# First feed-forward: VectorE subtracts the high part of the transposed x, in place of TensorE's subtraction and ScalarE's copy

**Profile.** One profiled execution on the slowest core, in us unless ns is written; L12 is line 12 of the kernel. 1 busy time (PEld: TensorE's weight loads), 2 busy tenths in 40 slices (PEclk: granted clock), 3 DMA queues, 4 the chain that ended last, 5 costly groups with the idle time before them and its releaser, 6 DMA issues.

```text
span 291.0 us, 3655 instructions; the slowest of 8 cores (288.1 to 291.0 us)
## 1 busy us (share of the span) xinstructions
PE 225.0 (77%) x1182; PEld 175.6 (60%) x1182; DVE 226.3 (78%) x483; ACT 142.6 (49%) x294; POOL 136.5 (47%) x155
## 2 busy tenths in 40 slices
PE   0038969699999568766796988999878996968785
PEld 0026647578888455642584544765667996656774
DVE  4789999988788988789979968689964476694581
ACT  2235656556655345677139562333453554633442
POOL 2475677568767515326352504565611053332540
PEclk9999998999999979997758897999989997998999
DMA  5997100000000000000000000000000000000001
GB/s 136 297 330 205 21 0 3 1 0 2 0 1 2 0 0 0 0 2 1 1 0 0 18 0 2 0 2 0 0 3 0 1 2 0 1 0 2 0 18 54
DMA packets 8050, 8.07 MB, mean 28 GB/s; under 512 B 2592, under 2 KB 7200, under 8 KB 8032
## 3 DMA queue, kind: packets, MB, share of 16 engines
q1 hardware_dynamic: 7216, 7.06, 8.5%
q10 hardware_dynamic: 816, 0.79, 0.9%
HBM read 7.19 MB, written 0.52 MB: 26 GB/s over the span
## 4 chain that ended last, share of the span: by engine, by line
DVE 43%; PE 23%; POOL 12%; issue 9%; ACT 9%; DMA 2%; SPq 0%; DVEq 0%; POOLq 0%; ACTq 0%
DVE xs_prefix L1146 4%; PE gu L295 4%; PE gu L297 4%; PE gu L296 4%; DVE xs_own L1146 4%; DMA X<-in_L_attn_x 2%; DVE h_room L639 2%; POOL hq L540 2%; DVE h_room L572 2%; POOL hq L543 2%; DVE stats L973 2%; POOL rstd L968 1%; PE hT_ps L302 1%; DVE w L398 1%; POOL m_xT L1316 1%
## 5 line engine op out<-in xcount | busy, mean ns | idle before, releaser
L295 PE MATMUL gu<-gu_hi,f_xT_hi 128*128 128x512 f32 (+1 forms) x72 | 30.8, 428 | 4.4 <-DVE h_room L639 2.6
L296 PE MATMUL gu<-gu_lo,f_xT_hi 128*128 128x512 f32 (+1 forms) x72 | 28.9, 402 | 0.0
L297 PE MATMUL gu<-gu_hi,f_xT_lo 128*128 128x512 f32 (+1 forms) x72 | 28.8, 400 | 0.0
L540 POOL TENSOR_TENSOR hq<-h_magic,h_room 128x704 f32<-128x704 bf16 (+1 forms) x12 | 18.0, 1497 | 22.2 <-DVE h_room L639 22.2
L526 POOL TENSOR_TENSOR xq<-x_magic,f_xn 128x256 f32<-128x256 bf16 x12 | 8.4, 704 | 23.8 <-DVE f_xn L631 23.8
L295 PE MATMUL xd<-dn_hi,hT_hi 128*128 128x256 f32 x60 | 18.6, 310 | 1.3 <-ACT hT_lo L714 0.7
L295 PEld LDWEIGHTS gu<-gu_hi,f_xT_hi 128*128 128x128 f32 x72 | 14.9, 206 | 7.5 <-DVE h_room L639 3.3
L302 PE MATMUL gu<-ident,wq 128*128 128x128 f32 x24 | 5.7, 385 | 16.9 <-POOL wq L413 15.5
L296 PE MATMUL xd<-dn_lo,hT_hi 128*128 128x256 f32 x60 | 17.2, 286 | 0.0
L1146 DVE SCALAR_TENSOR_TENSOR xs_own<-raw,taps,xs_own 128x512 f32<-128x512 f32 x15 | 15.4, 1041 | 2.1 <-ACT raw L1137 1.9
L297 PE MATMUL xd<-dn_hi,hT_lo 128*128 128x256 f32 x60 | 17.1, 285 | 0.0
(11 more groups left out here) (297 smaller groups left out, 800.2 us busy)
## 6 DMA issues: line engine op xcount, KB each, us to landing
in_raw<-in_L_attn_in_proj_w SPq DMA_DIRECT2D x1, 1160.0 KB, 15.1
fc_raw<-in_L_attn_fc_w SPq DMA_DIRECT2D x1, 1024.0 KB, 18.9
pj_raw<-in_L_attn_proj_w SPq DMA_DIRECT2D x1, 1024.0 KB, 20.6
X<-in_L_attn_x ACTq DMA_DIRECT2D x3, 256.0 KB, 14.8
w<-in_L_ffn_w_down SPq DMA_DIRECT2D x2, 352.0 KB, 9.0
out_raw<-in_L_attn_out_proj_w SPq DMA_DIRECT2D x1, 512.0 KB, 16.5
out_x<-X SPq DMA_DIRECT2D x4, 128.0 KB, 1.7
w<-in_L_ffn_w_gate SPq DMA_DIRECT2D x1, 384.0 KB, 4.0
```

Of the source, the lines that this page charges most:

```text
L295: pe.matmul(out, w_hi, m_hi, start=start, stop=False, skip_group_check=shared)
L296: pe.matmul(out, w_hi, m_lo, start=False, stop=False, skip_group_check=shared)
L297: return pe.matmul(out, w_lo, m_hi, start=False, stop=stop, skip_group_check=shared)
L540: pool.tensor_tensor(hq[:, odd, cols], h_magic[:, odd, cols], h[:, odd, cols], ALU.subtract)\
```

**Old kernel.**

| what | value |
|---|---|
| time, median of 3 runs | 294.71 us (293.46 to 294.92) |
| the profiled execution's own time | 292.75 us |
| its span on the slowest core (5) | 291.0 us |
| spans of all cores | 288.1 to 291.0 us |
| mean granted TensorE clock | 0.929 to 0.935 of full speed |
| busy on core 5: TensorE, VectorE | 225.0 us (77%), 226.3 us (78%) |
| busy on core 5: ScalarE, GpSimd | 142.6 us (49%), 136.5 us (47%) |
| chain that ended last | VectorE 43%, TensorE 23%, GpSimd 12%, ScalarE 9%, issue 9% |

**Task.**

```python
def _layernorm(x, axis=-1, eps=1e-05): ...
def fp4_quant_dequant(x):      # blocks of 16 along the last dimension
    scale = max(max|xb| / 6, 1e-12); xn = xb / scale
    return GRID[searchsorted(MID, |xn|)] * sign(xn) * scale
def fp4_linear(x, w):
    return einsum(fp4_quant_dequant(x), fp4_quant_dequant(w))
def ffn(x, w_gate, w_up, w_down):              # 256 -> 704 -> 256
    h = silu(fp4_linear(x, w_gate)) * fp4_linear(x, w_up)
    return fp4_linear(h, w_down)

x = x + 0.5 * ffn(_layernorm(x), ...)          # the first feed-forward
x = x + attn(_layernorm(x), ...)               # a Mamba2 block and a GELU MLP
x = x + 0.5 * ffn(_layernorm(x), ...)          # the second feed-forward
```

**Patch.** For the tiles 1 to 7 of the first feed-forward, VectorE computes the low part in one instruction, the bank minus the high part, between its scales and L610. TensorE's `subtract` into the bank and ScalarE's copy out of it are left out there. Tile 0 and the second feed-forward stay as they were.

```diff
+        def low_by_dve(n):
+            return 0 < n < TILES
...
         def ffn_dve(dve, k, first, end, base, others):
...
                 scales(dve, sch, largest[:, which], factor[:, which], scale[:, odd, which])
                 sch.close()
+
+            n = k + 1
+            if within(n) and low_by_dve(n):
+                dve.wait_ge(xhi_ready, n + 1)
+                dve.tensor_tensor(f_xT_lo[:, odd, :], xT_ps, f_xT_hi[:, odd, :].bitcast(F32), ALU.subtract).then_inc(xlo_ready, 1)
 
             if is_x:
                 xch.step(dve.scalar_tensor_tensor(blocks(f_xn[:, par], FP4_BLOCK), blocks(f_xn[:, par], FP4_BLOCK),
...
             def x_low():
-                if within(n) and n > 0:
-                    act.wait_ge(xrest_ready, n + 1)
+                if within(n) and n > 0 and not low_by_dve(n):
+                    act.wait_ge(xrest_ready, n + 2 - TILES)
                     act.activation(f_xT_lo[:, odd, :], xT_ps, ACT.Copy).then_inc(xlo_ready, 1)
...
             def rest_x():
-                if is_n:
+                if is_n and not low_by_dve(n):
                     pe.wait_ge(xhi_ready, n + 1)
                     subtract(pe, xT_ps, f_xT_hi[:, odd, :]).then_inc(xrest_ready, 1)
```

**After the run.** Change in run time: +0.55%.

| | before | after |
|---|---|---|
| time, median of all 22 runs each | 294.31 us (292.4 to 303.3) | 295.56 us (293.87 to 303.26) |
| ratio after to before | | 1.0055, 95% interval 1.0034 to 1.0075 |
| the profiled execution's own time, its span | 292.75 us, 291.0 us (core 5) | 297.1 us, 295.2 us (core 4) |
| busy on the slowest core: TensorE, VectorE, ScalarE, GpSimd | 225.0, 226.3, 142.6, 136.5 us | 225.8, 229.1, 140.2, 136.7 us |

The changed kernel is slower by 1.6 us by the ratio (1.0 to 2.2), 1.25 us by the medians.

What follows compares the result with a forecast made beforehand. It took the first feed-forward's chain to pass through all engines, with VectorE last in steps 0 to 2; +1.15, -0.25 and +0.38 summed to +1.3, taken as +1.1 us: 295.8 us, range 294.2 to 297.4.

Steps and rivals of the forecast that it cites:

- VectorE pays in the steps 0 to 2, 3 x 0.38 = 1.15 us: First feed-forward, steps 0 to 2: the chain runs on VectorE almost without a break, so all three subtractions are paid, +1.15 us.
- No wait for the high part: Ahead of VectorE's new subtraction: the high part should be there by then, so no wait was counted.
- The steps 3 to 5 give back 0.08 us each: First feed-forward: VectorE's idle time takes 0.38 us, TensorE's 0.12 falls away, GpSimd's later xq uses most slack; -0.25 in all.
- Step 6 pays, for ScalarE waits for VectorE's product there: First feed-forward: ScalarE waits 0.94 us for L614 before copying the turned h; the subtraction just before L614 adds 0.38 us.
- Some of the loss may vanish behind: Normalisation behind the first feed-forward: some of the +1.3 us may vanish there, so +1.1 us was taken.

**Why the prediction was right in its time and only partly in its reasons.**

The forecast was 295.8 us, +1.1, likeliest within half a per cent; measured were 295.56 us and a ratio of 1.0055 (1.0034 to 1.0075), which is +1.6 us, a loss just over half a per cent. The main cause of the loss is VectorE's own time where VectorE is last: the new subtraction and its wait cost 0.35 us in step 0, 0.32 in step 1 and 0.29 net in step 6, 0.96 us together. With the subtraction moved to VectorE in these three steps alone the kernel was as slow as with all seven (mean span of the cores 291.46 against 291.42 us, 289.94 before), and with it moved later in the step the cost of step 6 was gone. The spans alone would not show the cause, for with the subtraction moved in the other four steps alone, which cost nothing in the first feed-forward, the mean span was 291.22 us: a second cause, in the stages behind, comes on top (the last point below).

- **VectorE pays in the steps 0 to 2, 3 x 0.38 = 1.15 us.** Right for the steps 0 and 1: VectorE goes on without a gap there, and the scales-to-quantising stretch went from 0.12 to 0.47 us. Failed for step 2. The rows of before came from the one core of eight on which TensorE ran step 2 at its full clock, so that VectorE was last; on the other seven it was granted half its clock for a part of it, and on the core whose chain was followed as well (core 1) the chain runs on TensorE there. From GpSimd's first operation on hq, the quantised h, of tile 0 to that of tile 1 the kernel took 9.55 us before and 9.64 after, and over all traces the stretch to tile 2 was as long with the subtraction in step 2 as without it (17.89 us, error 0.18). Where TensorE kept its full clock in step 2 the subtraction did cost something, 8.53 us against 8.32, and even that is less than 0.38.
- **No wait for the high part.** Failed in step 6: ScalarE's copy ended 0.14 us behind the start of the scales, and the subtraction started 0.10 us behind the copy, 0.24 us behind the scales where the product of h had started 0.12 us behind them. With the three steps moved alone step 6 cost 0.50 us, not the predicted 0.38. In the whole change about 0.3 is left, because VectorE in the steps 2 to 5 gave 0.16 back in the same stretch (6.09 to 5.93 us with those steps moved alone).
- **The steps 3 to 5 give back 0.08 us each.** Right in the sum, by another way. VectorE's idle time does take the subtraction, and with these steps moved alone three stretches of 8.14, 8.14 and 6.09 us became 8.02, 8.16 and 5.93, together 0.26 us shorter where 0.25 was forecast. But it is not 0.08 a step. In the changed kernel one step went from 8.14 to 8.01 us on seven cores, and the next one did not (8.15 us). The reason was not the predicted one, that GpSimd's xq uses up its slack ahead of hq, for GpSimd still waited 0.50 us there. It is that the later xq ran together with VectorE's clamp of h, which took 0.51 us in place of 0.34. On the one core where this clamp took 0.34 the step took 8.01 us, and the step before it, whose clamp took 0.72, 8.38. With nobody computing the low part the clamp took up to 0.80 us, these stretches gained 0.09 us together, and the removal was worth nothing (ratio 1.0017, 0.9993 to 1.0040). In the eight traces of this case 105 such clamps began while a GpSimd operation had more than 0.15 us left, and every one ended 0.20 us behind that operation's end. The Trainium skill (Trainium Architecture — The Big Picture, What this means for kernel authors) says that the port pair which VectorE and GpSimd share is locked by one of them at a time and not divided; the trace agrees, for the clamp that starts 0.02 us behind GpSimd's operation ends 0.20 us behind its end.
- **Step 6 pays, for ScalarE waits for VectorE's product there.** Right in the mechanism, its size is in the second point. With the subtraction behind that product the stretch took 5.97 us and not 6.38.
- **Some of the loss may vanish behind.** Wrong, and the most instructive miss. Of the mean span's +1.48 us, 0.9 to 1.1 arise in the first feed-forward (1.08 by the stretches of the two traces, 0.9 if step 2 costs nothing) and some 0.4 to 0.6 behind it. There TensorE is granted half its clock in spells, on some cores of some executions more often than on others. A second such spell between 113 and 119 us makes the stretch from the prefix's subtraction to the first convolution 13.1 to 13.4 us long in place of 12.1 to 12.4. That is 1.2 us, and it doesn't make a slow core by itself. Of seven profiled cores with it, in the changed kernel and its variants, the four that were also granted only 0.94 of the clock from 178 to 260 us ended at 294.4 to 295.2 us, the three at 0.96 to 0.98 at 290.7 to 292.4. The slowest core of the kernel before had 0.94 there and no second spell, and ended at 291.0. In the kernel before no core of 200 ended at 294 us or above; after the change 5 of 144 did, with VectorE in the steps 2 to 5 alone 12 of 64, and that kernel lost 2.9 us by its ratio though its feed-forward was shorter. Since the slowest of eight cores sets the time, 7 of its 8 executions paid.

That the sum came out near is partly luck: the 0.38 us of step 2, which were hardly paid, are about what the wait in step 6 and the stages behind added. And the forecast held a loss within half a per cent likeliest, where the measured ratio lies just above.

A pure delay of 0.67 us behind the feed-forward raised the mean span by 1.56 us (error 0.30) and brought such spells; one of 0.92 us in the steps 0 and 1 raised it by 0.73 (error 0.28) and brought none on the four cores that can be read. So what counts may be how far the busy and the idle stretches of TensorE lie from each other, and not when they begin. That is a guess that fits these runs and is not shown: which distance decides was not tried, and how much of the changed kernel's last 0.4 to 0.6 us comes from it stays open: the means carry errors of 0.1 us or more, and the two kernels' spans were taken in different runs. The Trainium skill (TensorE: Matmul & The Clock Gate, HAM oscillation — how this bites in real kernels) tells of gaps between bursts of matmuls that bring the clock down again; the trace agrees, for TensorE does next to nothing from 101 to 104 us (0.07 us busy on the core that ended at 295.2 us), and is granted 0.61 and 0.50 of its clock in the two stretches of 3 us behind. Every profiled core has this first spell, in the kernel before too; no run shows what brings the second.

**What to carry to other kernels.**

Price an added instruction in each step of a pipeline by itself, on all profiled cores and not on the slowest one alone: the same 0.35 us were paid in full in two steps, with a wait on top in a third (0.50 us), and not at all or nearly so in the others, and the slowest core's chain was the exception in one of them. Work taken off an engine returns something only where that engine is last, and can be spent again where the work that now runs at another time collides with another engine's. On several cores, look at how the spans of the cores are spread before explaining a time: a few cores with more spells at the lower clock set it, so a kernel whose typical core is faster can be slower.

**What the runs showed of the hardware.**

- A VectorE subtraction 128x256 out of PSUM took 0.42 us, and the next instruction started 0.34 us behind its start, as had been read from the neighbouring row. With both operands in SBUF two of them took 0.67 us together behind the feed-forward, and one took 0.67 us by itself in step 0. There a GpSimd operation that had begun before ran until 0.39 us behind its start; whether it waited for that was not tried.
- VectorE's clamp in bf16 (128x704) takes 0.34 us. Where a GpSimd operation on SBUF had begun before it and had more than 0.15 us left, it ended 0.20 us behind that operation's end, in all 105 cases in eight traces, and took up to 0.83 us. Where it begins first (74.16 us in the kernel before, GpSimd's operation 0.03 us behind it) it keeps its 0.34, and GpSimd's operation takes 0.79 us in place of 0.62.
- Of eight cores with the same program one ran step 2 with TensorE at full clock, seven had it at half for a part: 8.32 against 9.41 to 10.02 us from hq of tile 0 to hq of tile 1.
- The mean granted clock of a core doesn't tell its span: 0.919 with 295.2 us and 0.918 with 290.5 us in one execution. The core with 290.5 us had more of its low clock early (0.91 before 92 us, against 0.96), the other one more of it later (0.89 against 1.00 from 112 to 127 us, 0.94 against 0.98 from 178 to 260).
